# The state's part of y put into y's bank ahead of the intra products, with S scaled and most low parts on GpSimd and a new order

**Profile.** The page is one execution under the profiler, slowest core; times in us unless marked ns, Lnnn a source line. Parts: engine busy times, 40 slices in busy tenths (PEclk is TensorE's granted clock), DMA queues, the critical chain, the costliest instruction groups (busy, mean ns, idle before and its releaser), DMA issues.

```text
span 155.3 us, 2995 instructions; the slowest of 8 cores (154.4 to 155.3 us)
## 1 busy us (share of the span) xinstructions
PE 138.9 (89%) x953; PEld 115.4 (74%) x953; DVE 118.4 (76%) x256; ACT 106.9 (69%) x201; POOL 96.0 (62%) x129
## 2 busy tenths in 40 slices
PE   0978998589999999999998999999999999999930
PEld 0757885468778856877973987699799999899930
DVE  0646977889849879798798999899887687636942
ACT  2058989989999779988957557482917944956500
POOL 8217995890866491998668955696664954714010
PEclk9999888888888888888888888888888888888886
DMA  3799800000000000000000000000000010100201
GB/s 113 222 286 340 302 32 0 2 4 2 0 2 0 0 4 0 0 0 4 0 0 0 6 2 4 0 0 4 0 0 0 35 37 2 68 0 2 72 0 68
DMA packets 3555, 6.27 MB, mean 40 GB/s; under 512 B 722, under 2 KB 2772, under 8 KB 3284
## 3 DMA queue, kind: packets, MB, share of 16 engines
q1 hardware_dynamic: 3248, 6.04, 12.0%
q10 hardware_dynamic: 292, 0.04, 0.2%
HBM read 5.03 MB, written 1.05 MB: 39 GB/s over the span
## 4 chain that ended last, share of the span: by engine, by line
PE 70%; issue 10%; ACT 7%; POOL 5%; DVE 4%; DVEq 1%; POOLq 1%; ACTq 0%
PE pZ L1403 8%; PE pZ L1301 8%; PE pT L1229 8%; PE pC L1266 6%; PE pY L1377 6%; PE pC L1454 6%; PE pC L1425 5%; PE pG L1365 4%; PE pE L1386 3%; PE pE L1334 3%; PE pE L1465 3%; PE pC L1284 3%; ACT L1025 2%; ACT sz L1091 2%; PE pE L1247 1%
## 5 line engine op out<-in xcount | busy, mean ns | idle before, releaser
L1208 ACT ACTIVATE w_f<-pC,colp 128x256 f32<-128x256 f32 x32 | 13.2, 474 | 10.2 <-PE pC L1425 10.0
L1425 PE MATMUL pC<-wz_hi,w_t 128*128 128x256 f32 x64 | 18.4, 319 | 0.1
L753 DVE SCALAR_TENSOR_TENSOR acc<-pC,colp,acc 128x510 f32<-128x510 f32 (+2 forms) x24 | 16.5, 738 | 1.5 <-ACT acc L1070 0.9
L1425 PE MATMUL pC<-wz_lo,w_t 128*128 128x256 f32 x64 | 17.4, 304 | 0.0
L1454 PE MATMUL pC<-w_t,uTh 128*128 128x256 f32 x56 | 16.0, 315 | 0.0
L1454 PE MATMUL pC<-w_t,uTl 128*128 128x256 f32 x56 | 15.5, 305 | 0.0
L1425 PEld LDWEIGHTS pC<-wz_hi,w_t 128*128 128x128 f32 x64 | 14.1, 220 | 0.8 <-DVE wz_lo L956 0.3
L1425 PEld LDWEIGHTS pC<-wz_lo,w_t 128*128 128x128 f32 x64 | 14.1, 220 | 0.3 <-issue 0.3
L1025 ACT ACT_TABLE_LOAD x10 | 12.8, 1283 | 0.2
L542 POOL TENSOR_TENSOR rsf<-vef,mhalf 128x2 f32<-128x2 f32 x4 | 2.8, 691 | 16.3 <-DVE vef L719 16.3
L599 POOL TENSOR_TENSOR acc<-acc,xbc 128x511 f32<-128x511 f32 x10 | 12.6, 1275 | 0.0
(11 more groups left out here) (196 smaller groups left out, 455.1 us busy)
## 6 DMA issues: line engine op xcount, KB each, us to landing
w_f<-w SPq DMA_DIRECT2D x2, 1024.0 KB, 12.3
X<-x SPq DMA_DIRECT2D x4, 256.0 KB, 6.9
out<-acc SPq DMA_DIRECT2D x8, 128.0 KB, 1.9
wx_f<-w_x SPq DMA_DIRECT2D x2, 384.0 KB, 6.8
wz_f<-w_z SPq DMA_DIRECT2D x1, 512.0 KB, 8.3
wout_f<-w_out SPq DMA_DIRECT2D x1, 512.0 KB, 12.3
b2f<-b ACTq DMA_DIRECT2D x2, 1.0 KB
colp<-cols ACTq DMA_DIRECT2D x1, 26.5 KB, 3.0
```

Source lines behind the costliest of these rows:

```text
L753: nc.vector.scalar_tensor_tensor(acc[q % RING][:, tap:L], conv_bank(q)[:, 0:L - tap], colp[:, w:w + 1], acc[q % RING][:, tap:L], ALU.mult, ...
L1208: nc.scalar.activation(hf[q % 2][:, c, :], pF[q % 2][:, c * HALF:(c + 1) * HALF], ACT.Gelu, bias=colp[:, m:m + 1]).then_inc(gelu_ready, 1)
L1425: last = nc.tensor.matmul(pF[q % 2][:, c2 * HALF:(c2 + 1) * HALF], w1_t[:, c, m * P:(m + 1) * P], part[n % 2][:, c, :], start=(c, k) == (0 ...
```

**Timings so far.**

| what | before |
|---|---|
| time, median of 3 runs | 157.66 us |
| the profiled execution: its time, its span on the slowest core | 157.23 us, 155.3 us |
| TensorE (PE) busy | 138.9 us, 89% |
| VectorE (DVE) busy | 118.4 us, 76% |
| ScalarE (ACT) busy | 106.9 us, 69% |
| GpSimd (POOL) busy | 96.0 us, 62% |
| chain of work that ended last | PE 70%, issue 10%, ACT 7%, POOL 5%, DVE 4% |

**Task.**

```python
zxbcdt = x @ in_proj_w.T                      # x after a layer norm; z, xBC, dt
xBC = silu(conv4(xBC) + conv_b)               # xs (8 heads of 64), B, C (128 states)
dt = softplus(dt + dt_bias); dA = exp(dt * A)
S = dA_t * S + xdt_t * B_t                    # per token, head: 64 x 128
y_t = S @ C_t
y = y + D * xh
y = y * silu(z)
y = y * rsqrt(mean(y * y) + 1e-5) * norm_w
attn = x + y @ out_proj_w.T
...
h = gelu(x @ ternary(W1).T + b1)
out = h @ ternary(W2).T + b2                  # 256 -> 1024 -> 256
```

**Modification.** Before the intra products of a tile that has a state, TensorE opens pY with a matmul of one row of zeros ("open y", 512 columns). VectorE then writes the scaled inter product straight into pY, and the intra products add to it. GpSimd's addition of t1 to xd is gone; "y" adds xd alone. The scaling of S moves from VectorE to GpSimd. The low parts of the hidden values are all made on GpSimd, except those of the last four steps (before, VectorE had the odd ones too).

```diff
         def lo_on_vector(i):
-            return i % 2 == 1 or i >= LAST
+            return i >= LAST
...
-            def add_inter(t):
-                if t % TB:
-                    pool.wait_ge(t1_ready, states(t))
-                    pool.wait_ge(xd_ready, t + 1)
-                    nc.gpsimd.tensor_tensor(xd[t % J][:], t1[:], xd[t % J][:], ALU.add).then_inc(yx_ready, 1)
+            def scale_state(t):
+                if 0 < t % TB < TB - 1:
+                    pool.wait_ge(inter_ps, states(t))
+                    pool.wait_ge(s_ready, states(t))
+                    pool.wait_ge(etot_ready, 1)
+                    nc.gpsimd.tensor_tensor(by_head(S[:]), by_head(S[:]), per_head(etot[:, t, :]),
+                                            ALU.mult).then_inc(s_scaled, 1)
...
             def inter_decay(t):
                 if t % TB:
                     dve.wait_ge(inter_ps, states(t))
-                    dve.wait_ge(wlo_ready, 2)
-                    need(dve, yx_ready, states(t) - 1)
-                    nc.vector.tensor_tensor(by_head(t1[:]), by_head(pG[:]), per_head(ecum[:, 0, t, :]),
+                    dve.wait_ge(y_open, states(t))
+                    nc.vector.tensor_tensor(by_head(pY[:]), by_head(pG[:]), per_head(ecum[:, 0, t, :]),
                                             ALU.mult).then_inc(t1_ready, 1)
...
             def y(t):
                 dve.wait_ge(intra_ps, t + 1)
-                if t % TB:
-                    dve.wait_ge(yx_ready, states(t))
-                else:
-                    dve.wait_ge(xd_ready, t + 1)
+                dve.wait_ge(xd_ready, t + 1)
...
             def intra(t):
...
+                if t % TB:
+                    pe.wait_ge(t1_ready, states(t))
                 for h in range(NH):
                     cols = slice(h * HD, (h + 1) * HD)
                     for half in (slice(0, P // 2), slice(P // 2, P)):
                         last = nc.tensor.matmul(pY[half, cols], R[:, t % TB, h, half], xtok[t % XTOKS][:, cols],
-                                                start=True, stop=True)
+                                                start=h == 0 and t % TB == 0, stop=h == NH - 1)
                 last.then_inc(intra_ps, 1)
+
+            def open_y(t):
+                if t % TB:
+                    pe.wait_ge(g_ready, t)
+                    zero = b2r[2 * HALF_ROWS // 2:2 * HALF_ROWS // 2 + 1]
+                    nc.tensor.matmul(pY[:].rearrange("p (j d) -> p j d", j=J), zero[:, 0:P],
+                                     zero.unsqueeze(1).to_broadcast([1, J, DM]),
+                                     start=True, stop=False).then_inc(y_open, 1)
```

More of the change, by code:

```diff
@@ L37 @@
 ORDER = [
[5 rows of a table removed]
-    ("uT lo", 2), ("conv in", 0), ("wdt hi", 0), ("store", 2), ("add inter", 4), ("tap0", 1), ("add inter", 0),
[4 rows of a table removed]
[L48 to L96, removed]
@@ L97 @@
-    ("ffn stats", 1), ("x1", 3), ("ln2 stats", 3), ("ffn out", 1), ("decay", 14), ("store", 7), ("store", 6),
-    ("skip", 4), ("skip", 5), ("hidden lo v", 9), ("down", 4), ("gate hi", 4), ("decay", 15), ("u2", 0),
-    ("gate hi", 5), ("gate square", 5), ("down", 5), ("u2T", 2), ("B G copy", 7), ("down", 6), ("add inter", 5),
-    ("hidden lo v", 11), ("u2T hi", 0), ("u2T lo", 3), ("gelu", 0), ("gelu", 1), ("x token", 7), ("down", 7),
-    ("hidden hi", 0), ("hidden hi", 1), ("ffn stats", 2), ("ln2 pow", 0), ("up", 8), ("hidden hi v", 12),
@@ L102 @@
-    ("gate square", 6), ("gate hi", 6), ("mask G", 6), ("hidden lo v", 12), ("gelu", 2), ("gelu", 3), ("up", 9),
-    ("ffn out", 2), ("hidden hi", 2), ("hidden hi", 3), ("hidden hi v", 13), ("hidden lo v", 13), ("x state", 5),
-    ("gate pow", 1), ("hidden hi v", 14), ("up", 10), ("up", 11), ("hidden lo v", 14), ("u2", 1), ("u2T hi", 1),
-    ("gelu", 4), ("gelu", 5), ("gate hi", 7), ("hidden hi v", 15), ("x state", 6), ("gate pow", 2),
-    ("hidden lo v", 15), ("skip", 6), ("attn pow", 1), ("hidden hi", 4), ("hidden hi", 5), ("mask G", 7),
@@ L107 @@
-    ("add inter", 6), ("gate square", 7), ("residual", 0), ("gelu", 6), ("gelu", 7), ("down", 8), ("down", 9),
-    ("skip", 7), ("hidden lo", 0), ("hidden hi", 6), ("u2T", 3), ("hidden hi", 7), ("ln2 pow", 1), ("hidden lo", 2),
-    ("add inter", 7), ("u2", 2), ("u2T hi", 2), ("gelu", 8), ("attn pow", 2), ("ffn pow", 0), ("hidden hi", 8),
-    ("gelu", 9), ("residual", 1), ("hidden lo", 4), ("ln2 pow", 2), ("ffn stats", 3), ("gelu", 10),
-    ("hidden hi", 9), ("hidden hi", 10), ("u2", 3), ("down", 10), ("down", 11), ("gelu", 11), ("hidden hi", 11),
@@ L112 @@
-    ("u2T hi", 3), ("up", 12), ("up", 13), ("gelu", 12), ("gelu", 13), ("up", 14), ("up", 15), ("gate pow", 3),
-    ("hidden lo", 6), ("attn pow", 3), ("ffn out", 3), ("ffn pow", 1), ("hidden lo", 8), ("down", 12), ("down", 13),
-    ("residual", 2), ("gelu", 14), ("ln2 pow", 3), ("residual", 3), ("hidden lo", 10), ("down", 14), ("down", 15),
-    ("gelu", 15), ("ffn pow", 2), ("ffn pow", 3),
[5 rows of a table added]
+    ("silu", 1), ("ln1", 2), ("u", 2), ("ln1 pow", 1), ("warm", 4), ("warm", 5), ("warm", 6), ("z silu", 1),
[3 rows of a table added]
@@ new lines @@
+    ("silu", 3), ("new state", 3), ("tap0", 8), ("silu", 4), ("taps", 0), ("x token", 0), ("uT lo", 2),
[4 rows of a table added]
+    ("softplus", 0), ("softplus", 1), ("taps", 2), ("uT", 3), ("z", 0), ("softplus", 2), ("softplus", 3),
+    ("softplus", 4), ("softplus", 5), ("softplus", 6), ("store", 1), ("softplus", 7), ("decay", 2), ("B G copy", 1),
+    ("softplus", 8), ("softplus", 9), ("softplus", 10), ("softplus", 11), ("dt", 0), ("inter decay", 0),
+    ("wout lo", 0), ("diff lhs", 1), ("softplus", 12), ("softplus", 13), ("decay", 3), ("store", 0),
@@ new lines @@
+    ("softplus", 14), ("conv in", 8), ("x token", 1), ("add tap1", 2), ("add tap1", 3), ("add tap1", 4),
+    ("add tap1", 5), ("step decay", 0), ("dt floor", 0), ("taps", 3), ("tap0", 10), ("abs sums", 0),
+    ("scale state", 3), ("scale state", 4), ("tap0", 11), ("w2", 0), ("dt in", 1), ("split sums", 0),
+    ("dt decay", 0), ("diff lhs", 2), ("z", 1), ("split sums", 1), ("log dt rows", 0), ("taps", 4), ("mix", 0),
+    ("mix", 1), ("x token", 2), ("decay", 4), ("dt", 1), ("decay", 5), ("x token", 3), ("warm", 7),
@@ new lines @@
+    ("new state", 0), ("y", 0), ("gate", 0), ("z silu", 6), ("skip", 0), ("inter decay", 1), ("taps", 5),
+    ("new state", 1), ("diff rhs", 0), ("diff rhs", 1), ("abs sums", 1), ("z", 2), ("B G copy", 2), ("add tap1", 6),
+    ("z", 3), ("gate lo", 0), ("y", 1), ("gate", 1), ("new state", 7), ("new state", 2), ("inter decay", 2),
+    ("conv in", 9), ("conv in", 10), ("mix", 2), ("x state", 0), ("gate lo", 1), ("y", 2), ("z", 4), ("sums", 0),
+    ("scale state", 0), ("silu", 6), ("mask G", 0), ("conv in", 11), ("z", 5), ("gate hi", 0), ("gate mean", 0),
@@ new lines @@
+    ("diff rhs", 2), ("silu", 7), ("conv in", 12), ("store", 2), ("gate", 2), ("B G copy", 3), ("head sums", 0),
+    ("xT", 0), ("mask G", 1), ("chunk decay", 0), ("mix", 3), ("gate square", 0), ("z", 6), ("xT", 1),
+    ("inter decay", 3), ("mix", 4), ("attn out", 0), ("silu", 8), ("head sums", 1), ("diff rhs", 3), ("z silu", 7),
+    ("gate lo", 2), ("silu", 9), ("silu", 10), ("silu", 11), ("gate hi", 1), ("add tap1", 7), ("diff", 0),
+    ("x state", 1), ("conv in", 13), ("skip", 1), ("B and G", 0), ("scale state", 1), ("diff", 1), ("diff", 2),
@@ new lines @@
+    ("inter decay", 4), ("attn stats", 0), ("B and G", 1), ("y", 3), ("diff", 3), ("conv in", 14), ("add tap1", 8),
+    ("gate", 3), ("new state", 4), ("state", 7), ("state", 0), ("mask G", 2), ("x1", 0), ("intra", 0), ("xT", 2),
+    ("decay", 6), ("B G copy", 4), ("gate lo", 3), ("gate square", 1), ("ln2 stats", 0), ("decay", 7), ("diff", 4),
+    ("inter", 1), ("gate mean", 1), ("y", 4), ("mix", 5), ("open y", 1), ("diff", 5), ("gate", 4), ("xT", 3),
+    ("x token", 4), ("attn out", 1), ("decay", 8), ("inter decay", 5), ("attn stats", 1), ("intra", 1),
@@ new lines @@
+    ("new state", 5), ("gate square", 2), ("gate lo", 4), ("y", 5), ("B and G", 2), ("state", 1), ("x state", 2),
+    ("gate", 5), ("x1", 1), ("gateT", 0), ("B and G", 3), ("decay", 9), ("z", 7), ("ln2 stats", 1), ("gate lo", 5),
+    ("x token", 5), ("add tap1", 9), ("inter", 2), ("state", 2), ("decay", 10), ("gate hi", 2), ("open y", 2),
+    ("gateT", 1), ("decay", 11), ("project", 0), ("diff", 6), ("B and G", 4), ("scale state", 2),
+    ("inter decay", 6), ("intra", 2), ("xT", 4), ("diff", 7), ("inter", 0), ("inter", 3), ("add tap1", 11),
@@ new lines @@
+    ("diff", 8), ("xT", 5), ("open y", 3), ("gate mean", 2), ("diff", 9), ("diff lhs", 3), ("skip", 2),
+    ("u2T lo", 0), ("project", 1), ("diff", 10), ("gateT", 2), ("diff", 11), ("intra", 3), ("diff", 12),
+    ("diff rhs", 4), ("skip", 3), ("B and G", 5), ("mix", 6), ("mix", 7), ("state", 3), ("xT", 6), ("attn out", 2),
```

(47 more changed lines are left out.)

**After the run.** The kernel now needs 3.5% more time.

The changed kernel takes 162.83 us (median of 8 runs, 162.49 to 163.71); the kernel before took 157.51 us beside it (10 runs). The ratio is 1.035, 95% interval 1.033 to 1.037: slower by 5.3 us. In some runs two or more cores show a granted clock of 0.96 or more; the slowest core, which sets the time, has 0.81 to 0.83 in all of those compared here. The profiled execution took 163.14 us, its span is 161.1 us on the slowest core (155.3 us before). TensorE is busy for 143.4 us (138.9 before), VectorE 113.0 (118.4), ScalarE 106.9 (106.9), GpSimd 97.4 (96.0). VectorE was relieved as intended; TensorE is busy 4.5 us longer, and its idle time grew by 161.1 - 143.4 - (155.3 - 138.9) = 1.3 us.

What follows compares the result with a forecast made beforehand. The prediction took TensorE to bound the kernel: 1.6 us for openings plus 0.5 us of stalls less 2.7 us refilled early gives -0.6 us, so 157.66 becomes 157.1 us, range 154.6 to 160.0.

Steps and rivals of the forecast that it cites:

- TensorE as the bound: From 90 to 105 us TensorE is busy for all of 15.00 us, VectorE for 13.59, GpSimd for 10.38.
- VectorE's relief as worth nothing in the tile loop: Taking S's scaling and six low parts from VectorE in the tile loop lies off the path; nothing there ends sooner.
- The openings at 0.27 us each: Six added matmuls of 512 columns that open y's bank hold TensorE 0.27 us each, 1.6 us in all.
- Half a microsecond of stalls: Intra products wait for gate, opening and VectorE's 0.70 us scaling; mostly covered by other matmuls, 0.5 us over six tiles.
- The strongest way to the other side: ScalarE's table switches hold z's bank, only 1 us is won, six openings stall TensorE: 161.3 us at worst.
- The early refill of 2.7 us: Moving z 0 to z 3 between convolutions and W1 ahead of the softplus refills 2.7 of 4.0 us lost up to 45 us.

**Why the prediction was wrong.**

The forecast was 157.1 us, a little faster: 1.6 us for the openings, 0.5 us of stalls behind them, 2.7 us won back early. The kernel took 162.83 us, 5.3 us more than before, outside the range.

The main cause of the slowdown is the six openings of y's bank by a matmul of one row, on a TensorE that has next to no idle time there: put alone into the kernel before, where nothing waits for them, they made it 3.73 us slower (157.54 to 161.27 us). The second cause is the new order's place for the feed-forward network's third pair of tiles: its second matmuls, the down products, need a bank that the second pair has not yet left. With those products alone moved to a free bank, the changed kernel went from 162.83 to 160.43 us, 2.4 us less. The new order wins about 1 us ahead of 60 us; this is read from TensorE's busy time and was not run alone. 3.7 + 2.4 - 1.05 = 5.1 us, of 5.3 measured; the second term is 2.2 us if each kernel is held against the kernel before that ran beside it.

- TensorE as the bound, and VectorE's relief as worth nothing in the tile loop: right. VectorE's busy time fell by 5.4 us and the kernel got slower; TensorE was full from 90 to 105 us in both kernels.
- The openings at 0.27 us each, 1.6 us in all: the mechanism was right (TensorE's own time), the size was not. They cost 3.7 us. The 0.27 us was read from a matmul with 128 rows, and the opening has one. It held TensorE for 0.48 us and the step behind it for 0.16 to 0.22 us more. With 128 rows of zeros instead, one edit, the opening fell to 0.27 us, the transposes behind it from 0.68 to 0.52 us, and the kernel to 160.49 us, 2.3 us less. The weight loads point to where the time goes: loads of 128 rows start 0.13 us after each other, below the running matmuls; the load of one row, and the load behind it, come late. Weight loads of the changed kernel around an opening, in the timeline (start us, length us, what):

```profile
100.40 0.22 PEld L1404 LDWEIGHTS pZ<-wout_lo,wx_hi 128*128 128x128 f32 x1
100.53 0.22 PEld L1404 LDWEIGHTS pZ<-wout_hi,wx_lo 128*128 128x128 f32 x1
100.90 0.20 PEld L1378 LDWEIGHTS pY<-b2r 1*128 1x128 f32 x1
101.37 0.47 PEld L1217 LDWEIGHTS pT<-ident,w_f 128*128 128x128 f32 x4 [0.27 <-issue]
```

The load for the opening starts 0.37 us behind the one before it, and the next, 0.47 us later. With 128 rows of zeros at the same place, the opening's load starts 0.13 us behind the one before it (99.39 after 99.26 us), and the next 0.26 us later. That a load cannot run below a matmul of another number of rows is inferred from these starts and from the edit to 128 rows, not shown by itself. Four transposes also take 0.68 instead of 0.52 us behind the intra products, whose weights have 64 columns, in the kernel before too (at 65.88 us). The Trainium skill says in TensorEngine Tiling (Array Packing), Key Properties: "Changing tiling mode (not just tile) drains the TensorE". The trace fits this, with 0.48 + 0.16 to 0.22 us against 0.27 us, but no run here shows that a matmul of one row changes the mode.

- Half a microsecond of stalls because intra products wait for the scaling: no such wait is in the list of TensorE's waits in the changed kernel; the new order covered them. The strongest way to the other side had the early refill win only 1 us and each opening stall TensorE for half a microsecond. It named the right place and, by chance, a near time (161.3 us): an opening costs 0.62 us as work, not 0.27 us and a wait, and the late loss was not in it.
- The early refill of 2.7 us, which "the rest of the loop has too little slack to lose it again": mis-sized. 2.17 us more work was done by 45 us, but 1.12 us were lost again by 60 us, where difference matmuls waited 1.2 us for ScalarE's exponentials. The refill is worth 1.05 us by TensorE's busy time.
- The late stage was not in the sum at all; that is the step left out. The order puts two up steps (the feed-forward network's first matmuls), 2.1 us, between the last down product of the second pair and the first of the third, and the way from there through statistics, GpSimd's power, ScalarE's residual and VectorE's output takes 4.4 us (133.8 to 138.2 us). TensorE stood still for 2.1 us, and the low clock behind it cost 1.2 us more; 2.4 of these 3.3 us came back with the free bank, since TensorE then waited 1.4 us a little later, for ScalarE's normalised input of the last pair. In the kernel before, the order has four up steps there, 4.3 us, and the way takes 5.1 us (129.0 to 134.1 us). The number of up steps stands in the two lists and the length of the way in the trace of the kernel before, so this could have been seen ahead of any run.
- The low parts moved to GpSimd: no wait of TensorE ends on them, and GpSimd was idle for 1.26 us just ahead of the power (it makes a norm's scale) that belongs to the late wait. They weren't moved back alone, so a small effect either way stays open.

The clock after the standstill was granted at 0.50 from 140 to 142 us, the 1.2 GHz level, and was back at 0.80 between 142 and 144 us. The Trainium skill, TensorE: Matmul & The Clock Gate, What's actually happening, says that the low rate is the default and activity releases it; this trace agrees, and with the standstill taken away the clock stayed at 0.81.

What the path of y bought is also seen. With it put back alone, TensorE's busy time fell by 2.3 us (143.4 to 141.1), yet the kernel took 162.50 us: GpSimd, which kept S and the low parts and got its six additions back, was busy 6 us longer between 75 and 120 us (34.4 against 28.0), and TensorE waited for it. The new path pays for GpSimd's relief with TensorE's time. With openings of 128 rows and the free bank together the kernel took 158.47 us, 0.93 us over the kernel before.

**What to carry to other kernels.**

On an engine without idle time, price an added matmul by one of its own shape, rows included, and with what it does to the step behind it; if only a matmul of another shape is in the trace, its time may be too low: here 0.27 us stood for 0.62 us. When an order is replaced as a whole, look up every place where a bank or buffer goes round, count the work that stands between its last reader and its next writer, and compare that with the way the data has to go. An edit that moves work back to a relieved engine tests that engine's new load too; to price a piece of work, put it alone into the kernel that is understood.

**What the runs showed of the hardware.**

At a granted clock of 0.81, a matmul of 1 row and 512 columns took 0.47 to 0.48 us of a full TensorE, one of 128 rows 0.26 to 0.27 us, and the step behind the first was 0.16 to 0.22 us longer. Four transposes behind matmuls with 64 columns of weights took 0.68 instead of 0.52 us. A standstill of 2.1 us was followed by 3.56 us at a granted clock of 0.54; with the down products in the free bank and that standstill gone, the clock stayed at 0.81.
